# A graph network's second round in another order, with bf16 parts read in place and an earlier bin layout

### Which function is being tuned?

```python
h = relu(layernorm(x)); x = x + layer0(h)            # typed messages, summed by target node
h = relu(layernorm(x)); x = x + layer1(h)
# layer1: 50,000 nodes of 16 channels, 850,000 edges with 48 attributes and a 3-vector
hid = relu(edge_attr @ w1 + b1); w = hid @ w2 + b2    # 48 -> 48 -> 320 weights for each edge
# round A
msg = [einsum('ei,eij->ej', h[dst], wa), einsum('ei,eij,ec->ejc', h[dst], wb, sh1)]
s0, v0 = batch_norm(segment_mean(msg, src))
# round B, with weights of its own
msg = einsum('ei,eij->ej', s0[dst], wa) + einsum('eic,ec,eij->ej', v0[dst], sh1, wb) / sqrt(3)
out = batch_norm(segment_mean(msg, src))
```

### What was edited?

A row grows from 86 to 88 words. The split into three parts keeps f32 words: the first part is the upper half of the word itself, the remainder is what is left after subtracting it, and so on; TensorE reads the upper halves with a step of two bf16. ScalarE's casts are gone. In round B VectorE builds 4 of 8 one-hot tiles instead of 6, in the summing stage 5 or 6 instead of 6; ScalarE builds the others. In round B the join and the two additions move into the next body but one, between other work, and the bins' numbers are loaded into registers between the multiplications. The layout of the bins and the clearing of the rows move ahead of layer 0's loop, and the copies of layer 0's sums from ScalarE to VectorE.

```diff
-VEC_AT, S_AT, SH_AT, DST_AT, ATTR_AT, ROW = 2, 14, 34, 37, 38, 86
-TURN_AT = ROW - 64
+VEC_AT, S_AT, SH_AT, DST_AT, ATTR_AT, ROW = 2, 14, 34, 37, 38, 88
+TURN_AT = 22
-DVE_TILES = 6
-DVE_TOO = 6
+DVE_TILES = (6, 5, 6, 5)
+DVE_TOO = 4
...
+        bparts = v[5].rearrange("p (s t q c) -> p s t q c", s=2, t=TPG, q=3)
+        bparts16 = v[5].bitcast(BF16).rearrange("p (s t c) -> p s t c", s=2, t=TPG)
...
# feed_sum: a slot of rows is free after the product
-                            sp.wait_ge(R.hot, g - (GPT - 1))
-                            sp.wait_ge(R.hot_too, g - (GPT - 1))
-                            sp.wait_ge(R.parted, g - (GPT - 1))
+                            sp.wait_ge(R.summed, g - (GPT - 1))
...
# summing stage, GpSimd (the first of two remainders)
-                    pool.wait_ge(R.cast0, g + 1)
-                    pool.tensor_tensor(row_rest[:, s], srow[:, s, :, 1:1 + SW], row_parts[:, s, :, 0], ALU.subtract
-                                       ).then_inc(R.rest, 1)
+                    pool.wait_ge(R.ld[s], 32 * turn + 32)
+                    pool.tensor_tensor(srow[:, s, :, 1 + SW:1 + 2 * SW], srow[:, s, :, 1:1 + SW], srow16[:, s, :, 3:2 + 2 * SW:2],
+                                       ALU.subtract).then_inc(R.rest, 1)
...
# TensorE, summing stage and round B
-                                                     row_parts[:, s, 4 * h + t, :, :].rearrange("p q c -> p (q c)"),
+                                                     srow16[:, s, 4 * h + t, 3:2 + 6 * SW:2],
-                                                 bparts[:, s % 2, 4 * h + t, :, :].rearrange("p q c -> p (q c)"), start=t == 0, stop=t == 3)
+                                                 bparts16[:, s % 2, 4 * h + t, 1:6 * NS:2], start=t == 0, stop=t == 3)
...
# round B, VectorE, the order in a group
-                        prepare(g, s, it)
+                        vectors(g, s, it)
+                        if ready:
+                            join(g - 2, (s - 2) % GPT)
+                        project(g, s)
                         if not f:
                             rest0(g - 1, before)
                         multiply(g, s, 0, f)
+                        at0 = bin_of(g - 2, 0) if ready else None
                         multiply(g, s, 1, f)
+                        at1 = bin_of(g - 2, 1) if ready else None
+                        if ready:
+                            add(g - 2, 0, at0)
                         reduce_(g, s, 0, first and s < 2)
+                        if ready:
+                            add(g - 2, 1, at1)
                         if not f:
                             rest1(g - 1, before)
                         multiply(g, s, 2, f)
...
-                        if not (first and s < 2):
-                            add(g - 2, (s - 2) % GPT)
```

More of the change, by code:

```diff
@@ L774, in sums, with rest @@
                 last_turn = pool.value_load(sum_turns[0:1, 0:1], min_val=TURNS - 2, max_val=STURNS - 2) + 1
-                def rest(g, s, first):
-                    pool.wait_ge(R.cast0, g + 1)
-                    if not first:
-                        pool.wait_ge(R.parted, g - (GPT - 1))
-                    pool.tensor_tensor(row_rest[:, s], srow[:, s, :, 1:1 + SW], row_parts[:, s, :, 0], ALU.subtract
-                                       ).then_inc(R.rest, 1)
+                def rest(g, s, turn):
+                    pool.wait_ge(R.ld[s], 32 * turn + 32)
+                    pool.tensor_tensor(srow[:, s, :, 1 + SW:1 + 2 * SW], srow[:, s, :, 1:1 + SW], srow16[:, s, :, 3:2 + 2 * SW:2],
+                                       ALU.subtract).then_inc(R.rest, 1)
@@ L783, in last @@
                 def last(g, s):
-                    pool.wait_ge(R.cast1, g + 1)
                     pool.wait_ge(R.rest, g + 1)
[L786 to L797, removed]
+                    pool.tensor_tensor(srow[:, s, :, 1 + 2 * SW:1 + 3 * SW], srow[:, s, :, 1 + SW:1 + 2 * SW],
+                                       srow16[:, s, :, 3 + 2 * SW:2 + 4 * SW:2], ALU.subtract).then_inc(R.parted, 1)
@@ new lines, in bin_of, with add @@
+                def bin_of(g, h):
+                    return pool.value_load(bin_sb[0:1, bass.ds(g + h * 8 * P, 1)], min_val=0, max_val=NB - 1)
+                def add(g, s, h, first):
+                    at = bin_of(g, h)
+                    if h == 0:
+                        pool.wait_ge(R.joined, g + 1)
+                    if h or not first:
+                        pool.wait_ge(R.added, 2 * g + h)
+                    own = node_sum[:, bass.ds(at * (4 * SW), 4 * SW)]
+                    pool.tensor_tensor(own, own, node_new[:, s % 2, h, :], ALU.add).then_inc(R.added, 1)
@@ L801, in body @@
                         g = it * GPT + s
-                        rest(g, s, first)
-                        if not (first and s == 0):
-                            last(g - 1, (s - 1) % GPT)
+                        rest(g, s, it)
                         if not (first and s < 3):
-                            add(g - 3, (s - 3) % GPT, first)
+                            add(g - 3, (s - 3) % GPT, 0, first)
+                        last(g, s)
+                        if not (first and s < 3):
+                            add(g - 3, (s - 3) % GPT, 1, first)
                 pool.wait_ge(stage_set_up, 2)
@@ L813, in sums @@
                 end = last_turn * GPT + (GPT - 1)
-                last(end, GPT - 1)
                 for i in range(3):
-                    add(end - 2 + i, (GPT - 3 + i), False)
+                    for h in range(2):
+                        add(end - 2 + i, (GPT - 3 + i), h, False)
             def back():
@@ L889, in _ @@
             count_bins(PIECES - 1, True)
+            pe.wait_ge(spread_done, 1)
+            half = TPG * HB // 2
+            for i in range(2):
+                pe.matmul(wide[0][:, i, 0:half], ones[0:TPG * LO, :], spread[0:TPG * LO, i * half:(i + 1) * half],
+                          start=True, stop=True).then_inc(count_done, 1)
             pe.wait_ge(bound_out, 1)
@@ L927, in _ @@
                     sum0_window(it)
[L929 to L933, removed]
             def edges():
@@ L1038, in turn_attr @@
                         half, k = slice(64 * (t // 4), 64 * (t // 4) + 64), t % 4
-                        last = pe.matmul(banks[1][half, k * P:(k + 1) * P], brow[:, s, t, TURN_AT:ROW], ident_sb[:, :], start=True, stop=True)
+                        last = pe.matmul(banks[1][half, k * P:(k + 1) * P], brow[:, s, t, TURN_AT:TURN_AT + 64], ident_sb[:, :], start=True, stop=True)
                     last.then_inc(R.turned, 1)
@@ L1146, in _ @@
                     z_leave(q * ZEACH + (ZFIRST + j))
[L1148 to L1173, removed]
             act.wait_ge(laid_out, 1)
@@ L1264, in sums, with hot_nodes @@
                 last_turn = act.value_load(sum_turns[0:1, 0:1], min_val=TURNS - 2, max_val=STURNS - 2) + 1
-                def cast0(g, s, turn, first):
+                def hot_nodes(g, s, turn, first):
                     act.wait_ge(R.ld[s], 32 * turn + 32)
[L1268 to L1276, removed]
                     wait_past(act, R.hot_too, g)
-                    for t in range(DVE_TILES, TPG):
-                        last = act.activation(node_sq[:, t - DVE_TILES, :], ids512[:, :], ACT.Square, scale=-1.0,
+                    for t in range(DVE_TILES[s], TPG):
+                        last = act.activation(node_sq[:, t - DVE_TILES[s], :], ids512[:, :], ACT.Square, scale=-1.0,
                                               bias=srow[:, s, t, 0:1])
@@ L1282, in hot_nodes @@
                     act.wait_ge(R.squared, g + 1)
-                    act.activation(node_hot[:, s, DVE_TILES:TPG, :], node_sq, ACT.Relu, scale=-1.0, bias=ones[:, 0:1]
-                                   ).then_inc(R.hot_too, 1)
+                    if not first:
+                        act.wait_ge(R.summed, g - (GPT - 1))
+                    act.activation(node_hot[:, s, DVE_TILES[s]:TPG, :], node_sq[:, 0:TPG - DVE_TILES[s], :], ACT.Relu,
+                                   scale=-1.0, bias=ones[:, 0:1]).then_inc(R.hot_too, 1)
                 def body(it, first):
                     for s in range(GPT):
[L1288 to L1292, removed]
+                        hot_nodes(it * GPT + s, s, it, first)
                 act.wait_ge(stage_set_up, 2)
@@ L1315, in relu @@
                     act.activation(bhT[:, s % 2, :], banks[0][:, :], ACT.Relu, bias=b1_sb[1][:, :]).then_inc(R.relu, 1)
-                def cast0(g, s, first):
-                    act.wait_ge(R.red, 4 * g + 4)
-                    if not first:
-                        act.wait_ge(R.summed, g - 1)
-                    act.copy(bparts[:, s % 2, :, 0], bmsg[:, s % 2]).then_inc(R.cast0, 1)
-                def cast1(g, s):
-                    act.wait_ge(R.rest, g + 1)
-                    act.copy(bparts[:, s % 2, :, 1], brest[:, s % 2]).then_inc(R.cast1, 1)
                 def squares(g, s, it):
```

(123 more changed lines are left out.)

69 lines of the change are left out of this document (18 added, 51 removed).

### What does the profiler show before the change?

One profiled execution on the slowest core, in us unless ns is written; L12 is line 12 of the kernel. 1 busy time (PEld: TensorE's weight loads), 2 busy tenths in 40 slices (PEclk: granted clock), 3 DMA queues, 4 the chain that ended last, 5 costly groups with the idle time before them and its releaser, 6 DMA issues.

```text
span 28659.0 us, 483073 instructions
## 1 busy us (share of the span) xinstructions
PE 19013.4 (66%) x137837; PEld 10751.0 (38%) x137837; DVE 19519.0 (68%) x37328; ACT 10318.0 (36%) x23410; POOL 15976.5 (56%) x18227
## 2 busy tenths in 40 slices
PE   5225777777777777776666566766666666666766
PEld 2222333333333333334556333333333333333333
DVE  7124666666666666667999866766776666667767
ACT  1002333333333333334999522322322222233322
POOL 1753555555555555556777555555555555555554
PEclk6556666666666666666777677777777777777777
DMA  4222222222222222222444211111111111111111
GB/s 128 46 75 103 82 86 82 86 82 86 82 86 82 86 82 86 82 86 84 118 118 118 70 33 34 34 33 34 35 34 33 33 32 33 33 34 35 35 34 32
DMA packets 1355296, 1864.35 MB, mean 65 GB/s; under 512 B 497379, under 2 KB 1137507, under 8 KB 1298789
## 3 DMA queue, kind: packets, MB, share of 16 engines
q1 hardware_dynamic: 835620, 1342.87, 15.5%
q0 software_dynamic: 483776, 469.85, 7.8%
q10 hardware_dynamic: 35842, 50.96, 0.5%
HBM read 1452.58 MB, written 409.77 MB: 65 GB/s over the span
## 4 chain that ended last, share of the span: by engine, by line
DVE 43%; issue 20%; another core or an unknown queue 16%; PE 13%; DVEq 4%; POOL 1%; ACTq 1%; DMA 0%; SPq 0%; ACT 0%; POOLq 0%
DVE arena L1649 8%; DVE arena L1767 6%; DVE arena L1716 6%; PE wide L1053 5%; DVE arena L1774 4%; DVE arena L1640 4%; DVE arena L1758 3%; DVE arena L1657 3%; DVEq L1794 2%; DVE arena L1723 2%; DVE arena L1667 2%; PE duo L1039 2%; PE wide L978 2%; PE duo L1045 2%
## 5 line engine op out<-in xcount | busy, mean ns | idle before, releaser
L622 POOL DMA_INDIRECT arena<-s_tab,arena x7072 | 6691.8, 946 | 5756.2 <-DMA arena<-rows_d 3091.1
L731 POOL DMA_INDIRECT rows_d<-arena x6656 | 6441.6, 968 | 4982.1 <-issue 4977.8
L978 PE MATMUL wide<-w,arena 64*128 64x320 f32 x13312 | 4188.1, 666 | 1912.1 <-DVE arena L1640 1184.6
L1053 PE MATMUL wide<-w,arena 64*128 64x320 f32 x14144 | 3772.2, 582 | 2222.0 <-DVE arena L1758 1331.9
L1640 DVE TENSOR_TENSOR arena<-wide,arena 128x640 f32<-128x640 f32 x3328 | 2655.0, 819 | 3300.8 <-remote 2786.2
L1758 DVE TENSOR_TENSOR arena<-wide,arena 128x640 f32<-128x640 f32 x3536 | 2822.1, 817 | 1796.7 <-remote 1358.8
L978 PEld LDWEIGHTS wide<-w,arena 64*128 64x128 f32 x13312 | 1643.0, 255 | 3568.8 <-issue 2794.3
L1053 PEld LDWEIGHTS wide<-w,arena 64*128 64x128 f32 x14144 | 1560.5, 227 | 3582.9 <-issue 2647.9
L1767 DVE TENSOR_REDUCE arena<-arena 128x32 f32<-128x640 f32 x3536 | 2782.4, 806 | 2.8 <-DVE arena L1758 1.7
L1649 DVE TENSOR_REDUCE arena<-arena 128x40 f32<-128x640 f32 x3328 | 2691.3, 809 | 0.0
L1039 PE MATMUL duo<-ident_sb,arena 128*64 128x128 f32 x14144 | 2123.1, 348 | 535.6 <-issue 483.9
(11 more groups left out here) (208 smaller groups left out, 27802.5 us busy)
## 6 DMA issues: line engine op xcount, KB each, us to landing
arena<-rows_d SPq DMA_DIRECT2D x3536, 172.0 KB, 2.3
arena<-in_attr SPq DMA_DIRECT2D x208, 1024.0 KB
arena<-rel SPq DMA_DIRECT2D x208, 1024.0 KB
arena<-in_attr_rows SPq DMA_DIRECT2D x208, 768.0 KB
arena<-s_tab,arena POOLq DMA_INDIRECT x7072
rows_d<-arena POOLq DMA_INDIRECT x6656
rows_d<-zero ACTq DMA_DIRECT2D x198, 172.0 KB, 1.8
side<-arena SPq DMA_DIRECT2D x16, 1040.0 KB
```

Of the source, the lines that this page charges most:

```text
L622: pool.indirect_dma_start(out=dst_, out_offset=None, in_=tab, in_offset=bass.IndirectOffsetOnAxis(ap=idx, axis=0)).then_inc(signal, 16)
L731: pool.indirect_dma_start(out=rows_d[t // 4], out_offset=bass.IndirectOffsetOnAxis(ap=ui[:, s % GPT, t:t + 1], axis=0), in_=M[:, s % GPT, ...
L978: last = pe.matmul(wide[k % 2][:, j, 0:WN], hT[half, s % 2, k * P:(k + 1) * P], w2_sb[0][half, :], start=True, stop=True)
L1053: last = pe.matmul(wide[k % 2][:, j, 0:WN], bhT[half, s % 2, k * P:(k + 1) * P], w2_sb[1][half, :], start=True, stop=True)
```

### How fast was the old version?

| | |
|---|---|
| median of 3 runs | 28,558.64 us (28,532.88 to 28,715.16) |
| the profiled execution | 28,660.62 us, span 28,659.0 us |
| VectorE busy | 19,519.0 us (68%) |
| TensorE matmul busy | 19,013.4 us (66%), mean granted clock 0.708 |
| GpSimd busy | 15,976.5 us (56%) |
| ScalarE busy | 10,318.0 us (36%) |

### What was predicted before the run?

VectorE, busiest but not full, was taken to set round B's pace, with TensorE's work limiting the gain. Savings of about 970, 90 and 150 us summed to 1,210 us, giving 27,350 us, range 26,650 to 28,050.

### Did it help?

The kernel now needs 6.7% more time.

The changed kernel took 30,515.33 us (median of 10 runs, 30,370.24 to 30,743.47) against 28,607.37 us of the kernel before in its 10 runs: ratio 1.0669, interval 1.0641 to 1.0698. It is slower by 6.7%, where 4% faster was forecast. In the profiled execution every compute engine but ScalarE has a smaller share, VectorE by 668 us of busy time; ScalarE, which took over tile builds, rose from 36% to 38%. The mean granted clock of TensorE fell from 0.708 to 0.686.

The account below looks back on a forecast made before the run.

Parts of the forecast that it names:

- a saving of 1.1 us in each of 884 groups of round B: Round B: 0.6 us from tile builds and about 0.5 us from the rest per group, about 970 us in all.
- 90 us in the summing stage: Summing stage: ScalarE loses two casts and gains half a tile, VectorE loses half a tile; about 0.1 us x 884 groups.
- 150 us before round A: Before round A: early bin layout starts clearing the rows during layer 0, filling over 100 us without compute; about 150 us.
- freed VectorE time in round B: Round B: about 2.0 us of idle time leaves VectorE's order and two tile builds of 0.305 us go; not all counted.
- a wait for TensorE: Round B: TensorE's work before the third multiplication, which already waited 0.53 us, keeps part of the freed time from counting.
- the read of every second bf16: Both stages: half-speed reads on TensorE's path give back 1.3 us x 884 groups, about 29,400 us; slower had chance 0.05.
- the work moved to ScalarE: Round B: two of six tile builds per group leave VectorE for ScalarE, 2 x 0.305 us.
- VectorE's wait before the additions: Round B: 1.56 us idle per group, to be cut by fetching registers during multiplications and moving the additions between other work.
- the wait before the multiplications: Round B: VectorE's idle time of 2.0 us per group before the multiplications, forecast to grow, with no size given.

### Why was the prediction wrong?

The forecast was 27,350 us, by a saving of 1.1 us in each of 884 groups of round B, 90 us in the summing stage and 150 us before round A. The kernel took 30,515 us.

The step that failed is the one that counted freed VectorE time in round B as time, less a wait for TensorE that was taken as fixed. How long VectorE waits for TensorE depends there on what GpSimd does. GpSimd gathers each group's node values in eight indirect transfers, 1.25 us each, 10.0 us in all. The 32 small products that sum a group's messages by node take 1.0 to 1.5 us, from their start to the semaphore that announces them, while no gathers run, and 9 to 10 us while they do; what TensorE has queued behind them, the next group's weights and hidden layer, is announced late as well. Before, one group's eight gathers ran under a VectorE group of 11.55 us at its shortest, and mostly ended before the next began. The change did free VectorE: its shortest groups fell to 9.30 us. That is less than 10.0 us, so the next group's rows landed while GpSimd still gathered; its gathers followed without a pause, 16 in a row at the median. VectorE stood through most of them, to run the next two groups while GpSimd waited 14.10 us for rows (in the stretch shown). A group went from 13.9 to 16.3 us, and round B from 12,326 to 14,349 us, 2,023 us more. That merging of two groups' gathers is the main cause of the slowdown.

It is shown by taking the merging away and leaving the rest. With one more wait on GpSimd, so that a group's gathers start only after the second multiplication of the group three before it, the changed kernel took 29,087 us, which gives back three quarters of the loss; what the last quarter is was not tested. With eight useless one-hot tile builds a group on VectorE, about 2.4 us of work more, it took 28,302 us, 2,213 us less than without them and 1.35% under the kernel before. With seven of eight gathers left out it took 24,753 us and 9.6 us a group. And the new order put alone into the kernel before made it 3.8% slower, which no cost of reading the parts or of moving tile builds to ScalarE can explain.

What was not the cause: the read of every second bf16, named in the forecast as the way to a slower kernel (about 29,400 us there; its terms add up to nearer 29,470). Read with a step, the node products take 1.47 us without gathers, as before, and 9.15 us with them where the gathers were paced (8.94 before). Nor the work moved to ScalarE, which stayed in the kernel with useless builds. Nor TensorE's clock: at full granted clock the node products took 9.87 us in the changed kernel and 8.56 us in the kernel before where gathers filled more than three quarters of that time (medians of 158 and 118 groups), and 1.0 us without gathers (11 and 3 groups). The new order is enough to slow the kernel, as said, but it is not needed: with the old order put back, the changed kernel took 30,843 us, slower still by about 1%, since the rest of the change alone brings the shortest groups to 10.3 us and their gathers still merge.

What was right: the order did remove VectorE's wait before the additions (1.56 to 0.06 us a group), and the forecast said that the wait before the multiplications would grow; it grew from 2.0 to 5.0 us, and the wait before the join, which adds up the three parts, from 0.43 to 1.9 us, more than all that was freed. The start came out better than forecast, 214 us instead of 150 us earlier, with the idle stretch ahead of round A gone. In the summing stage the sign was wrong: 166 us slower instead of 90 us faster, with VectorE and ScalarE at 94 and 95% instead of full. VectorE built half a tile less a group there, but a build took 0.40 us of its time instead of 0.38, and it now waits 0.20 us a group for TensorE's products before the join (89.5 us over 441 groups), where it waited for none; over 884 groups that is about 180 us. Why these products come later was not tested.

The warning stood in the profile: the waits before the multiplications were mostly "remote" (1,200 of 1,576 us), a releaser with no name, and I treated them as TensorE's ordinary work. The timeline before has the same signature, matmuls spaced by 0.7 us and more while the gathers run:

```profile
19968.21 0.94 POOL L622 DMA_INDIRECT arena<-s_tab,arena  x1 [0.30 <-issue]
19968.49 0.20 PE L1067 MATMUL pair<-arena 128*128 128x48 bf16 x1 [0.53 <-issue]
...
19969.19 0.26 PE L1067 MATMUL pair<-arena 128*128 128x48 bf16 x2 [0.50 <-issue]
...
19969.92 0.20 PE L1067 MATMUL pair<-arena 128*128 128x48 bf16 x1 [0.47 <-issue]
```

### What carries over to other kernels?

Where one engine's results come late during another's bursts, set the length of the loop against the length of a burst: here, freeing an engine let bursts run together and cost more than it freed. When a wait has no named releaser, set it beside what the other engines do at that time, and take the end of products from their semaphores instead of their shown ends. Adding useless work to the busiest engine is a cheap test: here the kernel got faster, so the phase between the loops was the limit and not the work. Pacing the bursts with one wait gave back three quarters of the loss.

### What did the runs show of the hardware?

TensorE's node products (32 bf16 products of 128x128 by 48 columns, with their weight loads) were announced 8.94 us after their first start while GpSimd's indirect gathers ran, against 1.47 us without, though the DMA engines were busy for 0.18 of the time and moved 33 GB/s in the stretch shown. The 1.47 us were taken at a granted clock of 0.50, the lower of its two levels (189 of 201 groups without gathers in the changed kernel); at full clock the same products took 1.0 us without gathers and 9.87 us with them. The announcements come close together after gathers: the 16 products that turn the attributes raised their semaphore 0.16 us after the hidden layer's where gathers had run, 1.98 us after it where none had (medians in the changed kernel). ScalarE shows no such delay in that stretch: its 2.56 us of tile work from 20016.01 were signalled at 20018.58. One gather alone does little: with seven of eight left out, the products took 1.1 us where a gather covered at least 0.8 of their time, 0.99 us where none did.

With most gathers gone, TensorE's granted clock in round B stood at 0.93 (18,000 to 19,000 us of that run), where it was 0.71 in the changed kernel (18,000 to 29,000 us).

The Trainium skill says on its page SBUF — State Buffer, section Who interferes with whom, of the ports of SBUF, that DMA never contends with a compute engine and that TensorE waits on nobody. These runs do not fit a reading of it by which gathers leave TensorE alone. Which part of a gather does it, GpSimd's making of it or the landing of 1,024 small rows, and whether weight loads, reads, the supply of instructions or only the semaphores suffer, was not separated and stays open.
